# Decays' exponentials kept in PSUM, the state's product in a score bank, and another order around x2's power

### Which function is being tuned?

```python
def _mamba2_block(x, norm_w, in_proj_w, conv_w, conv_b, dt_bias, A_log, D_skip, gnorm_w, out_proj_w):
    resid = x
    zxbcdt = _rms(x, norm_w) @ in_proj_w
    z, xBC = zxbcdt[..., :D_INNER], zxbcdt[..., D_INNER:D_INNER + CONV_DIM]
    dt = jax.nn.softplus(zxbcdt[..., -H_M:] + dt_bias)
    ...
    decay = jnp.exp(dt * A)
    dbx = dt[..., None] * xh
    def step(h, inp):
        dec, u, bt, ct = inp
        h = h * dec[:, :, None, None] + u[..., None] * bt[:, None, None, :]
        y = jnp.einsum('bhpn,bn->bhp', h, ct)
        return (h, y)
    ...
    y = ys.transpose(1, 0, 2, 3) + D_skip[None, None, :, None] * xh
    u = _rms(y.reshape(b, L, D_INNER) * jax.nn.silu(z), gnorm_w)
    return resid + u @ out_proj_w
...
def _cross_attention(x, enc, pad_mask, ln_w, ln_b, Wq, Wk, Wv, Wo):
    resid = x
    xn = _ln(x, ln_w, ln_b)
    ...
    p = jax.nn.softmax(scores, axis=-1)
    ctx = jnp.einsum('bhqk,bkhd->bqhd', p, v).reshape(b, Lq, D)
    return resid + ctx @ Wo
```

### Which lines change?

The exponentials of the decays are written back to the PSUM bank they came from, and VectorE's mixing product reads PSUM and writes SBUF. So banks 6 and 7 are released by the mixing product (`mix_ready`) where they were released by the exponential (`seg_exp`). The product of C and the state moves from bank 7 to bank 1, which the scores of both attentions also use, with waits to match. In GpSimd's `steps`, `x_dt` moves ahead of `y0_scale` and `x2_scale` ahead of `x_tail`; in TensorE's, `mix` moves ahead of `turn_xn`, and so it does in iteration 9 (the first of `last_steps`); iterations 10 and on keep their order.

```diff
@@ -254,7 +254,7 @@
         tp, tp1 = [ps[3], ps[4]], [ps[4], ps[0]]
         delta_ps, b_ps, xn_ps = ps[6], ps[4][:, 0:NS], ps[3]
         acc, hn_ps, u_ps = ps[5][:, 0:D], ps[5], ps[5]
-        x_ps, z_ps, inter_ps = ps[6], ps[7], ps[7]
+        x_ps, z_ps, inter_ps = ps[6], ps[7], ps[1]
         y_ps, proj = ps[2], ps[3][:, 0:D]
         dt_ps = ps[2][:, 256:256 + HM]
         cs_ps = ps[2][:, 0:2 * HM]
@@ -542,7 +542,7 @@
             for j in range(JX):
                 pool.tensor_scalar(skip[:, j, :], ident[:, :], dk[:, j:j + 1], None, ALU.mult).then_inc(skip_ready, 1)
             steps = [(h_scale, 2), (state_tail, 4), (halo, 2), (residual, 1), (seg_in, 3),
-                     (u_scale, 4), (conv_bc, 2), (x_weight, 3), (y0_scale, 1), (x_dt, 3), (x_tail, 3), (x2_scale, 4)]
+                     (u_scale, 4), (conv_bc, 2), (x_weight, 3), (x_dt, 3), (y0_scale, 1), (x2_scale, 4), (x_tail, 3)]
             last_steps = [(h_scale, 2), (state_tail, 4), (halo, 2), (seg_in, 3), (conv_bc, 2), (u_scale, 4), (x_dt, 3),
                           (x2_scale, 4), (x_tail, 3)]
             whole_only, carried_only = {x_dt, seg_in, u_scale, x2_scale}, {x_tail, state_tail}
@@ -640,7 +640,7 @@
             def seg_exps(t):
                 for g in (1, 0):
                     act.wait_ge(seg_done[g], full(t + 1))
-                    act.activation(seg[:, t % 2, g * 512:(g + 1) * 512], ps[6 + g][:, :], ACT.Exp).then_inc(seg_exp[g], 1)
+                    act.activation(ps[6 + g][:, :], ps[6 + g][:, :], ACT.Exp).then_inc(seg_exp[g], 1)
 
             def h_square(t):
                 act.wait_ge(h_ready, t + 1)
@@ -848,7 +848,7 @@
                 for g in (1, 0):
                     dve.wait_ge(seg_exp[g], full(t + 1))
                     s = seg[:, t % 2, g * 512:(g + 1) * 512].rearrange("p (h k) -> p h k", k=P)
-                    dve.tensor_tensor(s, s, gm[:, t - PRE, :].unsqueeze(1).to_broadcast([P, HM // 2, P]),
+                    dve.tensor_tensor(s, ps[6 + g][:, :].rearrange("p (h k) -> p h k", k=P), gm[:, t - PRE, :].unsqueeze(1).to_broadcast([P, HM // 2, P]),
                                       ALU.mult).then_inc(mix_ready[g], 1)
 
             def hn_norm(t):
@@ -1155,6 +1155,8 @@
                 for g, (h0, h1) in enumerate(G0):
                     w = (h1 - h0) * SK
                     pe.wait_ge(s0_sub[g], t)
+                    if g == 1:
+                        pe.wait_ge(inter_scaled, full(t - 3))
                     if g == 2 and t > 3:
                         pe.wait_ge(cs_exp, t - 3)
                         pe.wait_ge(gm_ready, full(t - 3))
@@ -1206,14 +1208,13 @@
                 pe.wait_ge(hnT_ready, t + 1)
                 pe.wait_ge(raw_moved[1], t)
                 pe.wait_ge(gz_ready, full(t))
-                pe.wait_ge(inter_scaled, full(t - 1))
-                pe.wait_ge(seg_exp[1], full(t - 1))
+                pe.wait_ge(mix_ready[1], full(t - 1))
                 project_channels(1, JB, raw_channels(t))
 
             def project_in(t):
                 pe.wait_ge(raw_moved[0], t)
                 pe.wait_ge(x_moved, max(t - 1, 0))
-                pe.wait_ge(seg_exp[0], full(t - 1))
+                pe.wait_ge(mix_ready[0], full(t - 1))
                 pe.wait_ge(state_new, max(t - 1, 0))
                 project_channels(0, 0, JX)
                 if t >= PRE:
@@ -1246,9 +1247,9 @@
                     pe.wait_ge(state_ready, 1)
                 else:
                     pe.wait_ge(state_new, t)
-                pe.wait_ge(raw_moved[1], upto(t + 2))
-                pe.wait_ge(gz_ready, full(t + 2))
-                pe.wait_ge(seg_exp[1], full(t + 1))
+                pe.wait_ge(s0_sub[1], upto(t + 4))
+                pe.wait_ge(s1_sub[1], full(t - 1))
+                pe.wait_ge(inter_scaled, full(t))
                 pe.matmul(inter_ps[:, :], xbc[:, t % 3, JC, :], state, start=True, stop=True).then_inc(inter_done, 1)
 
             def add_state(t):
@@ -1257,13 +1258,13 @@
                 pe.wait_ge(state_new, t)
                 pe.wait_ge(x_moved, t + 1)
                 pe.wait_ge(raw_moved[0], upto(t + 2))
-                pe.wait_ge(seg_exp[0], full(t + 1))
+                pe.wait_ge(mix_ready[0], full(t + 1))
                 pe.matmul(delta_ps[:, :], b_tok, dbxt, start=True, stop=True).then_inc(delta_done, 1)
 
             def turn_x(t):
                 pe.wait_ge(xbc_ready, t + 1)
                 pe.wait_ge(raw_moved[0], upto(t + 2))
-                pe.wait_ge(seg_exp[0], full(t))
+                pe.wait_ge(mix_ready[0], full(t))
                 pe.wait_ge(state_new, t)
                 pe.wait_ge(x_moved, t)
                 for k in range(DI // P):
@@ -1318,6 +1319,8 @@
                     w = (h1 - h0) * SK
                     pe.wait_ge(s0_sub[g], TILES)
                     pe.wait_ge(s1_sub[g], full(t))
+                    if g == 1:
+                        pe.wait_ge(inter_scaled, full(t + 2))
                     for k in range(KD):
                         pe.matmul(ps[g][:, 0:w], xnT[:, k, :], qk1[:, k, h0 * SK:h0 * SK + w], start=(k == 0), stop=False)
                     pe.matmul(ps[g][:, 0:w], ones65[:, :], mrow1[:, h0:h1, :], start=False, stop=True).then_inc(s1_ready[g], 1)
@@ -1337,9 +1340,8 @@
                 pe.wait_ge(state_new, t)
                 pe.wait_ge(raw_moved[1], upto(t + 2))
                 pe.wait_ge(gz_ready, full(t + 2))
-                pe.wait_ge(inter_scaled, full(t))
                 for g in (1, 0):
-                    pe.wait_ge(seg_exp[g], full(t))
+                    pe.wait_ge(mix_ready[g], full(t))
                     pe.matmul(ps[6 + g][:, :], after[:, :], seg[:, t % 2, g * 512:(g + 1) * 512], start=True,
                               stop=True).then_inc(seg_done[g], 1)
 
@@ -1368,7 +1370,7 @@
                 products(KT1, vo1, 0, p1_moved, full(t + 1))
                 products(KT1, vo1, 1, p1_moved, full(t + 1)).then_inc(o1_done, 1)
 
-            steps = [(turn_xn, 5), (mix, 4), (late_fill_first, 0), (scores0, 0), (turn_probs0, 1), (late_fill_second, 0), (turn_hn, 2), (add_state, 4),
+            steps = [(mix, 4), (turn_xn, 5), (late_fill_first, 0), (scores0, 0), (turn_probs0, 1), (late_fill_second, 0), (turn_hn, 2), (add_state, 4),
                      (project_bc, 2), (project_dt, 2), (turn_u, 4), (project_in, 2), (attend0, 1), (turn_x, 3), (decays, 3), (turn_b, 3),
                      (project_out, 4), (decays_between, 3), (inherit, 3)]
             whole_only = {inherit, turn_xn, mix, scores1, turn_u, decays_between, project_out, turn_probs1, attend1}
@@ -1423,7 +1425,8 @@
             last_steps = [(turn_xn, 5), (mix, 4), (turn_hn, 2), (add_state, 4), (project_bc, 2), (project_dt, 2),
                           (project_in, 2), (scores1, 5), (turn_u, 4), (turn_x, 3), (decays, 3), (turn_b, 3),
                           (project_out, 4), (decays_between, 3), (turn_probs1, 5), (inherit, 3), (attend1, 5)]
-            run_steps(LAST[:-2], last_steps, whole_only, carried_only)
+            run_steps(LAST[:1], [(mix, 4), (turn_xn, 5)] + last_steps[2:], whole_only, carried_only)
+            run_steps(LAST[1:-2], last_steps, whole_only, carried_only)
 
             run_steps(LAST[-2:-1], last_steps[:-1], whole_only, carried_only)
             run_steps(LAST[-1:], [(turn_xn, 5), (attend1, 6), (scores1, 5), (turn_probs1, 5), (attend1, 5)], whole_only, carried_only)
```

### Where does the old version spend its time?

How to read it: one execution, slowest core, us unless ns; L and a number is a source line. 1 busy time by engine, 2 the same in 40 slices (tenths; PEclk the granted TensorE clock), 3 DMA queues, 4 the chain that set the end, 5 groups by cost and what they waited for, 6 DMA issues and landing times. The chain is left out here.

```text
span 262.5 us, 3885 instructions; the slowest of 8 cores (254.9 to 262.5 us)
## 1 busy us (share of the span) xinstructions
PE 233.3 (89%) x1197; PEld 178.8 (68%) x1197; DVE 196.5 (75%) x498; ACT 119.4 (45%) x335; POOL 100.9 (38%) x168
## 2 busy tenths in 40 slices
PE   8989499998978989999799699699859979799994
PEld 6986397667747758678477478287647758567773
DVE  5469272667978989899799789886985789965460
ACT  0084021326449556665584574437340663452511
POOL 8200062032524245245445455592691537121100
PEclk9999869999999999999999979999986999999999
DMA  5879810101010010010100000000000000000000
GB/s 133 255 233 298 235 54 0 44 0 43 2 41 0 1 43 2 0 44 0 35 9 0 22 0 0 20 2 1 0 0 2 1 0 4 20 0 21 0 22 20
DMA packets 10676, 10.56 MB, mean 40 GB/s; under 512 B 1824, under 2 KB 10016, under 8 KB 10656
## 3 DMA queue, kind: packets, MB, share of 16 engines
q1 hardware_dynamic: 10368, 10.27, 13.7%
q10 hardware_dynamic: 288, 0.05, 0.1%
HBM read 9.79 MB, written 0.52 MB: 39 GB/s over the span
## 5 line engine op out<-in xcount | busy, mean ns | idle before, releaser
L1179 PE MATMUL ps<-vo,pT 128*128 128x256 f32 (+1 forms) x200 | 46.8, 381 | 1.0 <-ACT pT L569 1.0
L1179 PEld LDWEIGHTS ps<-vo,pT 128*128 128x128 f32 (+1 forms) x200 | 36.7, 190 | 8.2 <-issue 4.0
L953 DVE SCALAR_TENSOR_TENSOR xbc<-raw,cols,xbc 128x128 f32<-128x128 f32 x96 | 39.7, 428 | 1.1 <-ACT xbc L672 1.1
L1162 PE MATMUL ps<-qk,xT 128*128 128x462 f32 (+1 forms) x96 | 37.1, 508 | 0.6 <-DVE qk L1002 0.6
L1162 PEld LDWEIGHTS ps<-qk,xT 128*128 128x128 f32 x96 | 18.1, 190 | 13.6 <-issue 11.0
L1200 PEld LDWEIGHTS ps<-hnT,w_in 128*128 128x128 f32 x180 | 22.2, 196 | 7.4 <-issue 4.5
L563 ACT ACTIVATE sc<-sc 128x462 f32<-128x462 f32 (+1 forms) x32 | 16.4, 528 | 23.5 <-DVE sc L778 23.2
L447 POOL TENSOR_SCALAR st<-st 128x1 f32<-128x1 f32 x24 | 5.6, 233 | 55.6 <-ACT junk L606 24.5
L1200 PE MATMUL ps<-hnT,w_in 128*128 128x128 f32 x180 | 24.1, 284 | 2.3 <-ACT qk L705 2.0
L519 POOL TENSOR_TENSOR bc_part<-raw,cols 128x128 f32<-128x128 f32 (+1 forms) x24 | 13.4, 559 | 22.5 <-ACT xbc L672 21.2
L522 POOL TENSOR_TENSOR xbc<-xbc,bc_part 128x128 f32<-128x128 f32 (+1 forms) x24 | 19.8, 823 | 1.9
(11 more groups left out here) (176 smaller groups left out, 478.8 us busy)
## 6 DMA issues: line engine op xcount, KB each, us to landing
w_in<-in_in_proj SPq DMA_DIRECT2D x1, 1288.0 KB, 15.4
wk<-in_Wk SPq DMA_DIRECT2D x4, 256.0 KB, 5.4
wqT<-in_WqT SPq DMA_DIRECT2D x2, 512.0 KB, 8.5
xT<-in_xT SPq DMA_DIRECT2D x8, 128.0 KB, 2.2
wv<-in_Wv SPq DMA_DIRECT2D x1, 1024.0 KB, 13.5
wo<-in_Wo SPq DMA_DIRECT2D x1, 1024.0 KB, 16.8
xb<-in_x SPq DMA_DIRECT2D x8, 128.0 KB, 2.3
w_out<-in_out_proj SPq DMA_DIRECT2D x1, 512.0 KB, 14.9
```

Of the source, the lines that this page charges most:

```text
L953: i = dve.scalar_tensor_tensor(x, raw[:, j, k - 1:k - 1 + P], cw[:, j, k - 1:k], x, ALU.mult, ALU.add)
L1162: pe.matmul(ps[g][:, 0:w], xT[:, k, :], qk0[:, k, h0 * SK:h0 * SK + w], start=(k == 0), stop=False)
L1179: m = pe.matmul(acc, pT[0:rows, k, :], vo[0:rows, k * D:(k + 1) * D], start=(k == 0), stop=(k == len(kts) - 1))
```

### How long did it take before?

| | |
|---|---|
| time, median of 3 | 267.36 us |
| the profiled execution's own time | 264.25 us |
| span of its slowest core (profiled) | 262.5 us |
| TensorE busy | 233.3 us (89%) |
| VectorE busy | 196.5 us (75%) |
| ScalarE busy | 119.4 us (45%) |
| GpSimd busy | 100.9 us (38%) |
| mean granted TensorE clock of that core | 0.967 |

### Faster or slower?

Run time went down by 1.4%.

| | before | after |
|---|---|---|
| time, median of 4 | 266.27 us (264.87 to 267.99) | 262.23 us (261.6 to 262.64) |
| ratio | | 0.9857, 95% interval 0.9812 to 0.9902 |
| profiled execution: own time, span | 264.25, 262.5 us | 261.6, 259.9 us |
| mean granted clock of the profiled core | 0.967 | 0.954 |

A forecast was written before the change was run, and what follows sets the result against it. The prediction took TensorE as nearly full in the last 100 us, stopping at a few joints. It summed 2.5 + 0.75 + 0.9, about 4.1 us, less some 0.3: 3.8 us, giving 263.6 us, range 261.0 to 266.6.

The forecast's parts named there:

- The joint between iterations 8 and 9: TensorE's waits of 1.18 us for the exponential and 2.42 us for xn; about 2.5 of 3.6 us expected back.
- The way to a slower kernel that was feared: Later xn and tanh delay VectorE's convolution output in iteration 9: about 269 us; chance of over 1% slower 0.07.
- VectorE's mixing product, some 0.75 us a pair: In the whole tiles, reading PSUM avoids SBUF contention with GpSimd, gaining some 0.75 us a pair.
- The earlier state's product and dt*x in iteration 7: In iteration 7, one pair of mixing products with the earlier state's product and dt*x should give about 0.9 us.
- 0.3 us for banks held until the mixing product: In the whole tiles, a deduction of some 0.3 us for PSUM banks held until VectorE's mixing product.

### Why was the prediction right in its total and wrong in two of its terms?

The forecast was 263.6 us, 3.8 us less than the 267.36 us then known, and the kernel took 262.23 us, 4.04 us less than the 266.27 us that the kernel before has with a fourth run. The main cause of the measured outcome is TensorE's granted clock in iteration 9, the largest single term of a sum in which others are nearly as large. Before, it fell to 1.2 GHz for over 6 us after TensorE's pauses of 1.18 and 2.42 us, in all 8 cores, and held back matmuls that the chain needed. When nothing but unused matmuls were put into the 2.42 us pause, the clock stayed at 2.4 GHz and the distance between the exponentials of iterations 8 and 9 fell from 25.78 to 23.31 us, though TensorE went on 0.88 us later. So the clock is worth 2.5 us as measured, and some 3.4 with those 0.88 added (an estimate), of the 4.84 us that the change won there. Cores of one kernel (exponentials in PSUM and the state's product in bank 1, with the old orders) say the same: 21.7 us with the clock up, 25.0 to 25.4 with it low for 7 us or more.

But the clock was not won for nothing: in the changed kernel it falls in iteration 8, which costs some 1.7 us (below), so its net worth is some 1.7 us. VectorE's mixing product, quicker from PSUM, brings 1.6 us in iterations 9 and 10, these exponentials and the state's product in its new bank together 0.9 in iteration 8, and the waits that go in iteration 9 some 0.7; GpSimd's earlier dt*x product costs some 1.5. These estimates add up to 3.4 us, what the traces show from iteration 6 to the end; the timed runs give 3.8 us by the ratio, with 2.6 to 5.0 as its interval.

Point by point:

- The joint between iterations 8 and 9, where some 2.5 us of 3.6 us of waits were to come back. The mechanism, waits of TensorE that go, was right. The term was mis-sized: 4.84 us were measured. It counted the pauses and not the low clock that followed them, though that row stood in the trace of the kernel before (0.50 from 195 to 201 us). Less the clock's 3.4 us and the 0.75 us of the quicker mixing product, some 0.7 us are left for the waits themselves. The way to a slower kernel that was feared, a later xn and a later tanh, did not come: tanh started 4.39 us after iteration 8's exponentials, against 5.41 before (core 6).
- VectorE's mixing product, some 0.75 us a pair, because it reads PSUM. Right. The longest product fell from 1.53 to 0.69 us, iteration 10 came 0.85 us sooner, and with the exponentials put back into SBUF both were undone (1.53 us; 16.69 us in place of 15.84). The Trainium skill has this rule ("GPSIMD Engine Reference", 1. Specifications): GpSimd shares its SBUF interfaces with VectorE, and they contend when a VectorE instruction has two SBUF inputs. The runs agree: beside GpSimd's product, two inputs in SBUF 1.53 us, one in PSUM 0.69 at most.
- The earlier state's product and dt*x in iteration 7, some 0.9 us. This step failed. With the exponentials in PSUM and the state's product in bank 1, but the old orders, and the clock up, the stretch to iteration 8's exponentials did take 0.87 us less (22.34 against 23.22 us). In the changed kernel it took 1.60 us more (24.82). The clock fell there in all 8 cores, after pauses of 0.70 to 1.77 and of 1.4 us; with these filled it stayed up, and the stretch took 23.71 us, 23.1 without the fill's own 0.57 (an estimate). Some 0.8 us more went to the dt*x product of GpSimd, which the new order set beside VectorE's last three taps of the convolution (2.13 us against 1.34). One iteration earlier the same move cost 0.7 us again: the stretch to iteration 7's exponentials took 21.76 us against 21.04, with a VectorE instruction of 0.15 us taking 1.00 beside that product. The forecast had seen this move as a pure gain.
- Less 0.3 us for banks held until the mixing product. Nothing of it shows: no wait for a bank is among TensorE's waits after. What the prediction didn't price is what pays for it: with the product of C and the state left in bank 7, TensorE stopped 7.4 us for the mixing product, and the gain was gone (ratio 1.0037, 0.9995 to 1.008).

So the large errors, 2.3 us too little in iteration 9 and 3.2 us too much in iterations 7 and 8, cancelled for the most part; that the total came out is luck. The parts don't add either. The three new orders alone, in the kernel before, measured 0.9806 (0.9697 to 0.9915), the two changes of banks alone 0.9867 (0.9787 to 0.9947), both together 0.9857. From iteration 6's square to the end that is 114.1, 112.9 and 113.4 us, against 116.8 before. Each alone mostly keeps iteration 9's clock up, and that can be won only once; and by these traces the new orders brought nothing on top of the new banks.

### What carries over to other kernels?

Read the granted clock behind every pause of TensorE before pricing it: here the low clock after 3.6 us of pauses cost some 3.4 us (an estimate), and a change that moves a pause moves the fall of the clock, to a place where it may cost or not. The cheapest test of that is to fill the pause with matmuls that nobody reads. When VectorE and GpSimd both work from SBUF, a PSUM input takes VectorE's product out of the contention (0.69 us in place of 1.53), and moving a GpSimd product earlier moves the contention, too; look at what VectorE does there. Take a stretch that starts ahead of all that was moved: a landmark at iteration 7's exponentials would have missed 0.7 us here.

### What did the runs show of the hardware that was not expected?

- The fall isn't a matter of the pause's length alone: after a single wait of 3.05 us the clock stayed up in one core and fell in another, with the same instructions. In iteration 8 it fell in all 8 cores after pauses of 0.70 to 1.77 and of 1.4 us, and stayed up in all 8 in the kernel before, which paused there for 1.1 to 2.0, 0.25 and 0.57 us.
- A low clock can be free. In the changed kernel four cores ran at the low level for 3.4 us in iteration 9 (core 7, from about 198 to 201 us) and the other four didn't, and the stretch was 20.93 to 20.94 us in every core.
- A tiny instruction of VectorE isn't safe from the contention: `dt_a`, 128x8, took 1.00 to 1.02 us beside GpSimd's dt*x product in four cores of the changed kernel, and 0.15 us elsewhere.
